# A software pipeline of attention heads: the weighted sum's four parts and the reciprocals' chain are placed in other steps

## The edit

Every engine's list of the heads stage is put in another order; no operation is added to the loop of a pair or taken from it, and the loop runs one step less at the end. The weighted sum of a pair runs in steps 3, 0, 0, 1 in place of 2, 3, 0, 1. The reciprocal of the sums goes from the end of step 1 to the end of step 0, GpSimd's copy of it from step 2 to step 1, its transposes and their copy from step 1 to step 0. The features of the next pair go from step 0 to step 1 on TensorE and ScalarE, their low half on VectorE from step 1 to step 2. G goes from step 1 to step 2. Once in four pairs: sides go from step 10 of 16 to 9 (low half at 10), gT2 from 10 to 11, the fold and its copy from 14 to 13.

```diff
-HTAIL = 15
+HTAIL = 14
@@ GpSimd
-                    if t == 2 and 0 <= i - 1 < PAIRS:
+                    if t == 1 and 0 <= i - 1 < PAIRS:
                         copy_reciprocals(i - 1)
@@ ScalarE
+                    if g % 16 == 11 and 0 <= (g - 27) // 16 < B:
...
+                        act.copy(gT2[:, :], banks[5][:, :]).then_inc(h_gev, 1)
-                    if t == 0 and i + 1 < PAIRS:
-                        features_high(i + 1)
-                    if t == 1 and 0 <= i - 2 < PAIRS:
+                    if t == 0 and 0 <= i - 2 < PAIRS:
                         act.wait_ge(h_rcb_pe, i - 1)
                         if i - 2 >= 1:
                             act.wait_ge(h_pxn, i - 2)
                         act.copy(rcbc, banks[6][:, :]).then_inc(h_rcbc, 1)
+                    if t == 1 and i + 1 < PAIRS:
+                        features_high(i + 1)
+                    if g % 16 == 9 and g // 16 + 1 < B:
+                        side_high(g // 16 + 1)
+                    if g % 16 == 13 and 0 <= (g - 29) // 16 < B:
...
+                        act.copy(G[:, bg * T * D:(bg + 1) * T * D], banks[6][:, 0:T * D]).then_inc(h_gn, 1)
@@ TensorE, projection of step 3
                         pe.wait_ge(h_pxn, iz + 1)
-                        pe.wait_ge(h_al, min(iz + 3, PAIRS))
+                        pe.wait_ge(h_al, min(i + 2, PAIRS))
+                        pe.wait_ge(h_rcbc, min(i - 1, PAIRS))
                         pe.wait_ge(h_xl, min((g + 5) // 16 + 1, B))
-                        if (g - 31) // 16 >= 0:
-                            pe.wait_ge(h_gn, min((g - 31) // 16 + 1, B))
+                        if (g - 29) // 16 >= 0:
+                            pe.wait_ge(h_gn, min((g - 29) // 16 + 1, B))
@@ TensorE, after the transposes of the exponentials
-                    if t == 0 and i + 1 < PAIRS:
+                    if t == 1 and i + 1 < PAIRS:
...
                         features(i + 1)
-                    if t == 1 and 0 <= i - 2 < PAIRS:
...
+                    if g % 16 == 9 and g // 16 + 1 < B:
...
                         sides(g // 16 + 1)
+                    if t == 0 and 0 <= i - 2 < PAIRS:
+                        pe.wait_ge(h_rcd, i - 1)
+                        if i - 2 >= 1:
+                            pe.wait_ge(h_z, 2 * (i - 2))
+                        for tt in range(T):
+                            mm = transpose(banks[6][:, tt * P:(tt + 1) * P], rcd[:, tt, :, :].rearrange("p u d -> p (u d)"))
+                        mm.then_inc(h_rcb_pe, 1)
+                    if g % 16 == 13 and 0 <= (g - 29) // 16 < B:
...
-                    if 0 <= g - 6 < HSTEPS:
-                        ia, m = divmod(g - 6, T)
-                        if m == 0:
+                    ia = (g - 7) // T
+                    parts = {3: (0,), 0: (1, 2), 1: (3,), 2: ()}[t]
+                    if 0 <= ia < PAIRS and parts:
+                        if t == 3:
                             pe.wait_ge(h_pt, 8 * ia + 8)
                             if ia >= 1:
                                 pe.wait_ge(h_pxn, ia)
...
+                        for m in parts:
+                            for h in range(2):
+                                mm = pe.matmul(banks[4][h * D:(h + 1) * D, :], xd[:, ia // 4 % 2, m, 0, :],
+                                               pT_all[:, ia % 2, h, m, :], start=(m == 0), stop=(m == T - 1))
+                        if t == 1:
                             mm.then_inc(h_av, 1)
-                    if t == 1 and 0 <= i - 3 < PAIRS:
+                    if t == 2 and 0 <= i - 3 < PAIRS:
                         ig = i - 3
                         pe.wait_ge(h_lr, 2 * ig + 2)
@@ VectorE: maxima; at t == 2 pxn; at t == 0 the leaky ReLU; then
+                    if t == 2 and i + 1 < PAIRS:
+                        features_low(i + 1)
+                    if g % 16 == 10 and g // 16 + 1 < B:
+                        side_low(g // 16 + 1)
                     if g < HSTEPS:
                         for h in range(2):
                             dve.wait_ge(h_mx, 2 * g + h + 1)
@@ and behind the masks of the step
-                    if t == 1 and i + 1 <= PAIRS:
-                        if i + 1 < PAIRS:
-                            features_low(i + 1)
-                    if t == 1 and 0 <= i - 1 < PAIRS:
+                    if t == 0 and 0 <= i - 1 < PAIRS:
                         dve.wait_ge(h_E, 8 * i)
...
-                    if g % 16 == 10 and g // 16 + 1 < B:
-                        side_low(g // 16 + 1)
```

More of the change, by code:

```diff
@@ L672, in heads_act @@
                                      banks[2 + h][:, :].rearrange("p (m c) -> p m c", m=T)).then_inc(h_pt, 1)
+                    if g % 16 == 11 and 0 <= (g - 27) // 16 < B:
+                        bg = (g - 27) // 16
+                        act.wait_ge(h_G, 4 * bg + 4)
+                        if bg >= 1:
+                            act.wait_ge(h_gn_pe, bg)
+                        act.copy(gT2[:, :], banks[5][:, :]).then_inc(h_gev, 1)
                     if t == 3 and 0 <= i - 2 < PAIRS:
@@ L700, in heads_act @@
                         act.copy(rcbc, banks[6][:, :]).then_inc(h_rcbc, 1)
[L701 to L716, removed]
+                    if t == 1 and i + 1 < PAIRS:
[3 more added lines that the diff above has]
+                    if g % 16 == 13 and 0 <= (g - 29) // 16 < B:
+                        bg = (g - 29) // 16
+                        act.wait_ge(h_gn_pe, bg + 1)
+                        if bg == 0:
+                            act.wait_ge(s_normed, CHUNKS)
+                        act.copy(G[:, bg * T * D:(bg + 1) * T * D], banks[6][:, 0:T * D]).then_inc(h_gn, 1)
             square(0, 2)
@@ L983, in heads_pe @@
                         features(i + 1)
-                    if t == 1 and 0 <= i - 2 < PAIRS:
[L985 to L992, removed]
-                    if g % 16 == 10 and g // 16 + 1 < B:
-                        if i - 2 >= 0:
+                    if g % 16 == 9 and g // 16 + 1 < B:
+                        if i >= 2:
                             pe.wait_ge(h_rcbc, i - 1)
                         sides(g // 16 + 1)
-                    if g % 16 == 14 and 0 <= (g - 30) // 16 < B:
-                        bg = (g - 30) // 16
+                    if t == 0 and 0 <= i - 2 < PAIRS:
[6 more added lines that the diff above has]
+                    if g % 16 == 13 and 0 <= (g - 29) // 16 < B:
+                        bg = (g - 29) // 16
                         pe.wait_ge(h_gev, bg + 1)
@@ L1319, in heads_dve @@
                                                      ALU.max, mx2[:, f, h:h + 1]).then_inc(h_mx, 1)
[L1320 to L1324, removed]
                     if t == 2 and 0 <= i - 2 < PAIRS:
@@ L1331, in heads_dve @@
                         dve.tensor_tensor(pxn[:, :], banks[4][:, :], rcbc, ALU.mult).then_inc(h_pxn, 1)
+                    if t == 0 and 0 <= i - 3 < PAIRS:
+                        for h in range(2):
+                            dve.wait_ge(h_z, 2 * (i - 3) + h + 1)
+                            dve.scalar_tensor_tensor(out=zz[:, h, :], in0=zz[:, h, :], scalar=0.01, in1=zz[:, h, :],
+                                                     op0=ALU.mult, op1=ALU.max).then_inc(h_lr, 1)
+                    if t == 2 and i + 1 < PAIRS:
+                        features_low(i + 1)
+                    if g % 16 == 10 and g // 16 + 1 < B:
+                        side_low(g // 16 + 1)
                     if g < HSTEPS:
```

## What the kernel has to compute

```python
def gat_layer(x, graph, W, b):
    h = x @ W
    s = jnp.einsum('bnd,bmd->bnm', h, h) * graph
    s = jnp.where(s == 0.0, NEG_INF, s)
    a = jax.nn.softmax(s, axis=2)
    return jnp.einsum('bnm,bmd->bnd', a, h) + b
heads = jax.vmap(lambda W, b: gat_layer(flow_x, graph, W, b))(Wh, bh)   # 8 heads, x is (16, 512, 64)
x = jax.nn.leaky_relu(cat, negative_slope=0.01)                          # cat: the heads side by side
out = gat_layer(x, graph, W_out, b_out)
```

## The kernel as it stood

| what | value |
|---|---|
| median of 3 runs | 1715.11 us (1699.75 to 1721.76) |
| profiled execution, its own time | 1721.86 us |
| its span | 1720.1 us |
| TensorE busy | 1511.6 us (88%) |
| VectorE busy | 1216.5 us (71%) |
| ScalarE busy | 1114.4 us (65%) |
| GpSimd busy | 570.4 us (33%) |
| granted TensorE clock, mean | 0.925 |

### One profiled run, no edit

The page is one execution under the profiler, slowest core; times in us unless marked ns, Lnnn a source line. Parts: engine busy times, 40 slices in busy tenths (PEclk is TensorE's granted clock), DMA queues, the critical chain, the costliest instruction groups (busy, mean ns, idle before and its releaser), DMA issues.

```text
span 1720.1 us, 28535 instructions
## 1 busy us (share of the span) xinstructions
PE 1511.6 (88%) x8508; PEld 932.9 (54%) x8508; DVE 1216.5 (71%) x2906; ACT 1114.4 (65%) x2449; POOL 570.4 (33%) x1130
## 2 busy tenths in 40 slices
PE   6999598998989989999899899899979995699992
PEld 5666344444544444444444444444447774578882
DVE  3343777777778777777777777777645888846676
ACT  3222477777777778777777777777745673467781
POOL 1100334344444344344334344444233551411010
PEclk9999699999999999999999999999966997868885
DMA  8000000000000000000000000000000000000002
GB/s 147 1 1 0 1 1 1 1 1 1 1 1 1 1 1 1 1 1 1 1 1 1 1 1 1 1 1 1 1 1 1 1 1 1 1 1 1 0 2 49
DMA packets 30731, 10.09 MB, mean 6 GB/s; under 512 B 29056, under 2 KB 30080, under 8 KB 30592
## 3 DMA queue, kind: packets, MB, share of 16 engines
q1 hardware_dynamic: 28608, 7.75, 2.4%
q10 hardware_dynamic: 1984, 0.66, 0.2%
HBM read 6.30 MB, written 2.10 MB: 5 GB/s over the span
## 4 chain that ended last, share of the span: by engine, by line
issue 36%; POOL 24%; PE 18%; DVE 6%; ACT 2%; POOLq 0%; DVEq 0%; ACTq 0%
POOL pb L458 7%; POOL pn L459 7%; PE bank L887 7%; PE bank L752 5%; POOL ng L463 5%; POOL rcd L436 4%; PE bank L858 2%; PE bank L857 1%; DVE X L1105 1%; PE bank L866 1%; PE bank L868 1%; DVE mean L1103 1%; DVE X L1124 1%; DVE vare L1110 1%; DVE v_st_all L1131 1%
## 5 line engine op out<-in xcount | busy, mean ns | idle before, releaser
L1318 DVE CUSTOM_DVE_ANT_0 sc<-bank,A 128x512 f32<-128x512 f32 x512 | 332.9, 688 | 204.7 <-PE bank L957 204.2
L691 ACT ACTIVATE pr<-ex,ng 128x512 f32<-128x512 f32 x512 | 366.8, 722 | 134.2 <-POOL ng L463 132.4
L752 PE MATMUL bank<-ident,pr 128*128 128x128 f32 x2560 | 382.0, 290 | 3.4 <-ACT pT_all L671 1.6
L752 PEld LDWEIGHTS bank<-ident,pr 128*128 128x128 f32 x2560 | 289.8, 147 | 155.5 <-issue 98.0
L671 ACT COPY pT_all<-bank 128x512 f32<-128x512 f32 x512 | 275.1, 592 | 119.2 <-PE bank L752 119.1
L1337 DVE SCALAR_TENSOR_TENSOR ex<-sc 128x512 f32<-128x512 f32 x512 | 331.8, 690 | 0.0
L458 POOL TENSOR_SCALAR pb<-mx 128x2 f32<-128x2 f32 x256 | 131.0, 512 | 590.4 <-DVE mx L1318 589.3
L1012 PE MATMUL bank<-pT_all,xd 128*64 128x512 f32 x1024 | 278.6, 621 | 44.1 <-DVE z L1331 42.9
L953 PEld LDWEIGHTS bank<-x_st_all,hr 64*128 64x128 f32 x512 | 48.3, 185 | 213.6 <-issue 205.3
L887 PE MATMUL bank<-hb,pT_all 128*128 128x64 f32 x1024 | 156.1, 307 | 0.4 <-ACT pT_all L604 0.4
L887 PEld LDWEIGHTS bank<-hb,pT_all 128*128 128x128 f32 x1024 | 153.9, 231 | 0.7 <-ACT pT_all L604 0.6
(11 more groups left out here) (168 smaller groups left out, 2274.8 us busy)
## 6 DMA issues: line engine op xcount, KB each, us to landing
G<-in_x_dram SPq DMA_DIRECT2D x4, 512.0 KB, 9.3
X<-in_x_dram SPq DMA_DIRECT2D x4, 512.0 KB, 6.8
out_dram<-X SPq DMA_DIRECT2D x16, 128.0 KB, 2.2
A<-in_adj_dram SPq DMA_DIRECT2D x4, 256.0 KB, 4.5
v_st_all<-in_L_gnn_Wh_dram ACTq DMA_DIRECT2D x4, 128.0 KB, 5.9
wo_all<-in_L_gnn_W_out_dram SPq DMA_DIRECT2D x1, 256.0 KB, 2.9
ex<-in_L_gnn_W_dram ACTq DMA_DIRECT2D x4, 32.0 KB, 7.5
bh_col<-in_L_gnn_bh_dram SPq DMA_DIRECT2D x8, 0.5 KB, 2.1
```

The source lines that it names most:

```text
L691: act.activation(pr[:, 2 * f + h, :], ex[:, 2 * f + h, :], ACT.Exp, bias=ng2[:, f, h:h + 1], scale=-GROW, accum_out=h_ls[:, i % 2, h, t:t ...
L752: return pe.transpose(to, of, ident[0:parts, 0:parts])
L1318: dve.tensor_tensor_reduce(sc[:, 2 * f + h, :], banks[h][:, :], A[:, t, :], 1.0, LOWEST, ALU.mult, ALU.max, mx2[:, f, h:h + 1]).then_inc(h ...
```

## Expected

The prediction took TensorE to bound the heads stage, its idle time being the gain. From 1715 us it took 83 us for waits, added 20 us given back and took 3 us for the tail: 1649 us, range 1615 to 1695.

## On the chip

New time over old: 0.9408, so faster.

The change takes the kernel from 1718.43 us to 1616.24 us (medians of 4 runs each, 1608.67 to 1633.62 after); the ratio is 0.9408 with a 95% interval of 0.93 to 0.9516.

A forecast was written before the change was run, and what follows sets the result against it.

The forecast's parts named there:

- TensorE's idle time is the gain to be had: Heads stage, 600 to 1000 us: TensorE sets the pace, busy 183.29 of 200 us; the gain can come from its idle 16.7 us.
- all three waits go, 83 us: Heads stage: TensorE's waits for normalised product, sides' low half and G's copy vanish; 1.29 us a pair, 83 us over 64 pairs.
- the features' low half gives back 20 us: Step 2, VectorE: low half now follows the normalisation, step 3's projection waits; 0.2 to 0.4 us a pair, near 20 us.
- The way to no gain that I named: Features' high half queues behind ScalarE's exponentials, delaying VectorE; projection waits 1.3 us a pair: 1715 us; within 2% given 0.17.
- one step less in the tail is worth 3 us: End of the loop: running one step less in the tail saves about 3 us.
- the sides as a small term: Heads stage: the projection's waits for the low half of the next batch's x, 12.1 us of 31.6 us in 400 us.

## Looking back

### Why the prediction was right, and where a step was off

The time was forecast at 1649 us (1615 to 1695) with 0.76 on a gain of over 2%; it came out at 1616.24 us, a ratio of 0.9408 (0.93 to 0.9516). The direction was as forecast, but the time lies only 1.24 us inside the range: the gain was 102 us, not 66 us. In the two profiled executions, 112.1 us apart, the heads stage gave 89.8 us where the forecast had 83 - 20 = 63 us. The part behind it gave 23.0 us; the forecast had 3 us there, and most of it is clock that is not shown to come from the change. How near the lower end the time fell is in part chance.

**Main cause.** TensorE sets the pace of the heads stage (below: from its first to its last scores) and runs its list in order. The old order put the first part of a pair's weighted sum in step 2, ahead of the normalisation that frees its bank: a hole of 1.18 us in an ordinary pair. Starting the sum in step 3 and putting the sum over heads (G) in step 2 takes the pair from 15.57 to 14.41 us, 1.16 x 64 = 74 us. With the weighted sum alone put back, the hole is again 1.18 us, the pair 15.58 us, and the stage 84.5 us longer. But this half alone is worth next to nothing: with only the sum and G moved the stage took 1036.8 us, against 1038.8 us before. The other half is that the batch sides, made once in four pairs, come one step earlier, in a bank that the chain of reciprocals, spread over earlier steps, has emptied by then. It too is worth next to nothing alone: with only the sum put back the stage took 1033.5 us. With the sides alone put back the stage is 72.0 us longer than after the change, with the reciprocals' chain alone put back 157.0 us, since sides and fold then wait for the bank in the very step in which the reciprocals fill it. The two halves don't add up, because what one wait gives free the next one takes. Not tried alone is the copy of G's bank (gT2), which now comes one step later.

**That TensorE's idle time is the gain to be had: right.** It was busy 183.29 of 200 us before and 198.24 us after. VectorE, at 169.87 of 200 us after, did not become the bound.

**That all three waits go, 83 us: right for two, nearly for the third.** The waits for the normalised product and for G's copy went; that for the sides fell from 29.9 us to 9.0 us over the whole span (2.02 to 0.59 us each). By TensorE's busy time in these windows of 200 us its idle time is about 1.36 us a pair before (pairs of 16.33 us) and 0.13 us after (14.96 us): 79 us in 64 pairs, an estimate. Its busy time fell by about 0.14 us a pair, 9 us more, which the forecast did not have. Part of that is in the old kernel's trace: after three of its 15 waits for the sides the clock fell, and the batch took some 67.0 us in place of 65.34 us.

**That the features' low half gives back 20 us, 0.2 to 0.4 us a pair at the projection: near in size, unevenly spread.** With features and fold put back an ordinary pair is 0.10 us shorter; the pair with the sides is 0.60 us shorter, since there the features' low half stands ahead of the sides' low half on VectorE and the projection waits 0.58 us. That makes about 0.9 us in four pairs, 14 us in all, an estimate. The same run does not show it in its total (951.4 us against 949.0 us for the stage), since the fold put back costs about as much: the projection then waits 1.00 us for G's copy. The way to no gain that I named, 1.3 us a pair at the projection, did not come.

**That one step less in the tail is worth 3 us: not told apart.** The part behind the last scores took 23.0 us less in the two profiled executions, most of it clock: TensorE stayed near half clock for about 30 us longer before than after. Over eight profiles that part took 464.5 to 509.8 us.

**What the forecast did not see** is that the moves hang together. It counted the sides as a small term (12.1 us of waits in 400 us) and the reciprocals' chain not at all; putting one of them back costs 72 or 157 us, since a longer wait is paid twice, as idle time and as half clock behind it. With the sides put back, TensorE stood still for 2.94 us and then took 5.76 us for work that else takes 3.09 us.

The Trainium skill, page "PSUM — Partial Sum Buffer", section "Engine vs sequencer instructions", says that matmuls start and complete in program order. The trace agrees: with the weighted sum put back, G stood ready behind it and started only at 718.10 us, after the wait of 1.18 us.

### What to carry to other kernels

In a software pipeline of in-order engines, put work whose inputs are long ready between the engine's last use of a bank and the work that must wait for it (and see that what it waits for does not come late for another reason: G as a filler alone took only 0.37 us off a wait of 1.18 us), and move the producer of a rare item (here once in four pairs) as many steps ahead as its bank allows. Look at the rare steps apart from the ordinary ones: a faster loop reaches them sooner, and their waits grow until they have eaten the gain. When parts of a change are tried one at a time, "no gain alone" is no proof that a part is useless.

### What the runs showed of the hardware

I had not expected that waits this short cost clock. With 2.57 us (sum and G moved alone) and 2.94 us (sides put back) of an idle TensorE, the granted clock fell from 1.00 to 0.50, and the matmuls behind took 1.8 to 1.9 times as long; with the 0.59 us waits of the changed kernel it stayed at 1.00. It does not happen after every such wait. A lower clock followed 3 of the 15 waits for the sides in the kernel before (2.02 us in the median), 11 of 15 with sum and G moved alone (2.57 us) and 14 of 15 with the sides put back (2.94 us); in the one batch of that last kernel which it spared, the step of the wait took 7.01 us, against 9.71 us in the median. The Trainium skill, page "TensorE: Matmul & The Clock Gate", section "Why this matters for your kernels", warns against idle stretches of TensorE between bursts of matmuls, which put its clock back to half; the trace agrees where it fell: in the four windows of 2 us from 618 us on, with the 2.94 us wait ending at 620.24 us, the granted clock was 0.77, 0.50, 0.50 and 0.53.
